# A selective-scan tower: the output bias moved to VectorE, low halves behind the statistics, sums between the o products, weight copies spread

### What is the reference?

```python
def _block(x, g, bt, Wi, bi, cw, cb, wd, bd_, wB, bB_, wC, bC_, wo, bo):
    h = _layernorm(x, g, bt)
    uv = h @ Wi.T + bi
    u, v = (uv[..., :D], uv[..., D:])
    uc = _dwconv_causal(u, cw, cb)                 # 4 taps
    delta = jax.nn.softplus(uc @ wd.T + bd_)
    Bm = uc @ wB.T + bB_
    Cm = uc @ wC.T + bC_
    y = _selective_scan(uc, delta, Bm, Cm)         # h = h*exp(-delta) + uc*Bm; y = sum(h*Cm)
    y = y * jax.nn.sigmoid(v)
    return x + (y @ wo.T + bo)
```

### What was edited?

VectorE adds bout itself, just ahead of the X update, in place of GpSimd. VectorE makes the low halves of h (dve_hlo) after the statistics and ahead of inp and the scan, in place of ahead of the X update (but in the first and the seventeenth round). TensorE makes the sums of tiles 2 and 3 between the o products of tiles 1 and 2, in place of behind all four. ScalarE's high copies of the next weights are spread over three rounds and stand ahead of dec.

```diff
--- before.py
+++ after.py
@@ -323,17 +323,12 @@
                 pl.wait_ge(s["dv_uclo"], 2 * i + 2)
 
             for i in range(STEPS):
-                c, l, p = i % NC, i // NC, i % 2
                 if i:
                     low_gate(i)
                     low_conv(i)
                 else:
                     low_conv(i)
                     low_gate(i)
-                pl.wait_ge(s["ac_xn"], TPC * (i + 1))
-                pl.wait_ge(s["dw_b"], 16 * (i // NC + 1))
-                xx = X[:, TPC * c:TPC * (c + 1), :]
-                pl.tensor_tensor(xx, xx, bout[:].unsqueeze(1).broadcast_to([P, TPC, D]), ALU.add).then_inc(s["bou"], 1)
             def clamp(a):
 
                 f, e = fg[:, a % 2, :, 1:], eqk[:, a % 2]
@@ -557,6 +552,12 @@
                     if i >= 2:
                         ac.wait_ge(s["pe_c"], 2 * (i - 1))
                     ac.copy(uchi[:, p], uc[:, p]).then_inc(s["ac_uchi"], 1)
+                if c == 2 and l + 1 < LAYERS:
+                    act_w(ac, "u", l + 1)
+                if c == 3 and l + 1 < LAYERS:
+                    act_w(ac, "z", l + 1)
+                if c == 0 and 1 <= l < LAYERS:
+                    act_w(ac, "o", l)
                 if i == STEPS + 1:
                     act_exps(ac, 1)
                 if 1 <= i <= STEPS:
@@ -568,11 +569,6 @@
                         r = slice(P - PH[h], P)
                         ac.activation(dec[0:PH[h], h, :, 1:], MM[0 if h else 3][r, :].rearrange("p (b s) -> p b s", b=BPC),
                                       ACT.Sigmoid, bias=pc[r, k // NC, h, BD:BD + 1], scale=-1.0).then_inc(s["ac_dec"], 1)
-                if c == 2 and l + 1 < LAYERS:
-                    act_w(ac, "u", l + 1)
-                    act_w(ac, "z", l + 1)
-                if c == 3 and l + 1 < LAYERS:
-                    act_w(ac, "o", l + 1)
                 if i <= STEPS:
                     act_ln(ac, i + 2)
                 if i == 0:
@@ -798,7 +794,7 @@
                             o = uc[r, p, h, :].rearrange("p (b s) -> p b s", b=BPC)
                             dv.scalar_tensor_tensor(out=o, in0=u[r, p, h, :, k:k + S], scalar=pc[r, l, h, W1 + k - 1:W1 + k],
                                                     in1=o, op0=ALU.mult, op1=ALU.add).then_inc(s["dv_conv"], 1)
-                if i <= STEPS:
+                if i == 0 or i == STEPS:
                     dve_hlo(dv, i + 1)
                 if i == 0:
                     dv.wait_ge(s["pl_f"], 6)
@@ -813,6 +809,10 @@
                 if 2 <= i:
                     k = i - 2
                     kc = k % NC
+                    dv.wait_ge(s["ac_xn"], TPC * (k + 1))
+                    dv.wait_ge(s["dw_b"], 16 * (k // NC + 1))
+                    xx = X[:, TPC * kc:TPC * (kc + 1), :]
+                    dv.tensor_tensor(xx, xx, bout[:].unsqueeze(1).broadcast_to([P, TPC, D]), ALU.add).then_inc(s["bou"], 1)
                     dv.wait_ge(s["ac_y"], k + 1)
                     dv.wait_ge(s["bou"], k + 1)
                     for t in range(TPC):
@@ -822,6 +822,8 @@
                                                 in1=xx, op0=ALU.mult, op1=ALU.add).then_inc(s["dv_x"], 1)
                 if i:
                     dve_ln(dv, i + 2)
+                if 0 < i < STEPS:
+                    dve_hlo(dv, i + 1)
                 if 1 <= i <= STEPS:
                     k = i - 1
                     if k == 0:
@@ -955,13 +957,14 @@
                     pe.wait_ge(s["dv_sglo"], 2 * (k + 1))
                     pe.wait_ge(s["lo_wo"], k // NC + 1)
                     for t in range(TPC):
+                        if t == 2:
+                            sums((2, 3)).then_inc(s["pe_y"], 1)
                         if k >= 1 and t % 2 == 0:
                             pe.wait_ge(s["dv_x"], TPC * (k - 1) + t + 2)
                         r = five(pe, OP[t // 2][:, (t % 2) * D:(t % 2 + 1) * D], whi["o"][k // NC % 2], wlo["o"][k // NC % 2], slice(0, D),
                                  sghi[:, k % 3], sglo[:, k % 3], slice(t * P, (t + 1) * P), rows=True)
                         if t % 2:
                             r.then_inc(s["pe_o"], 1)
-                    sums((2, 3)).then_inc(s["pe_y"], 1)
                 if i == STEPS + 1:
                     pe_keys(pe, 1)
                 if 1 <= i <= STEPS:
```

### What did one profiled run look like?

The page is one execution under the profiler, slowest core; times in us unless marked ns, Lnnn a source line. Parts: engine busy times, 40 slices in busy tenths (PEclk is TensorE's granted clock), DMA queues, the critical chain, the costliest instruction groups (busy, mean ns, idle before and its releaser), DMA issues.

```text
span 711.2 us, 11513 instructions
## 1 busy us (share of the span) xinstructions
PE 621.2 (87%) x4068; PEld 536.0 (75%) x4068; DVE 451.2 (63%) x1067; ACT 373.1 (52%) x944; POOL 286.9 (40%) x286
## 2 busy tenths in 40 slices
PE   1468999999999999888767886888999999999997
PEld 1347877877888787777766785657777899999996
DVE  6698999898899988466756555354757233333333
ACT  1766756766776665355546777344565322222220
POOL 6876677666567666254743222121000011111110
PEclk9978999999999999798988999899999999999999
DMA  5600010002000000000002000243200399999973
GB/s 126 172 0 2 1 62 11 1 2 73 1 1 7 1 0 1 1 1 0 1 1 67 1 1 1 67 133 151 94 2 1 124 288 330 311 327 309 322 229 106
DMA packets 24065, 59.21 MB, mean 83 GB/s; under 512 B 5496, under 2 KB 13040, under 8 KB 24008
## 3 DMA queue, kind: packets, MB, share of 16 engines
q1 hardware_dynamic: 19616, 53.70, 23.3%
q0 software_dynamic: 4128, 4.57, 2.9%
q10 hardware_dynamic: 264, 0.20, 0.1%
HBM read 53.70 MB, written 1.57 MB: 78 GB/s over the span
## 4 chain that ended last, share of the span: by engine, by line
PE 61%; DVE 15%; ACT 9%; issue 7%; POOL 6%; DMA 2%; SPq 0%; DVEq 0%; ACTq 0%; POOLq 0%
PE mm L184 14%; PE mm L1776 8%; PE op L1794 7%; PE op L184 6%; PE mm L1782 5%; PE mm L949 4%; DVE uc L799 4%; ACT xn L395 2%; PE tp L896 2%; PE op L1762 2%; PE op L1764 2%; POOL nb L268 1%; DVE hs L843 1%; DVE sl2T L1599 1%; PE mm L1689 1%
## 5 line engine op out<-in xcount | busy, mean ns | idle before, releaser
L1620 DVE SCALAR_TENSOR_TENSOR ac<-mm,b1b,gl 128x128 f32<-128x128 f32 x128 | 36.1, 344 | 92.1 <-ACT gl L1487 92.1
L1390 POOL DMA_DIRECT2D oall<-osb x30 | 20.8, 693 | 181.8 <-DVE osb L1612 181.8
L799 DVE SCALAR_TENSOR_TENSOR uc<-u,pc,uc 128x512 f32<-128x512 f32 (+1 forms) x96 | 77.3, 819 | 18.9 <-ACT uc L530 16.6
L1487 ACT ACTIVATE gl<-mm,b1b 128x128 f32<-128x128 f32 x128 | 36.5, 368 | 97.7 <-PE mm L1782 97.7
L184 PE MATMUL mm<-uchi,whi_z 128*128 128x512 f32 (+1 forms) x160 | 66.9, 418 | 5.0 <-ACT dec L569 5.0
L395 ACT ACTIVATE xn<-X,nb,rs 128x192 f32<-128x192 f32 x80 | 37.3, 538 | 58.2 <-POOL nb L268 58.1
L184 PE MATMUL mm<-uchi,wlo_z 128*128 128x512 f32 (+1 forms) x160 | 64.2, 401 | 0.0
L1776 PE MATMUL mm<-sl2T,w1b 128*128 128x128 f32 x512 | 62.5, 275 | 0.0
L1776 PEld LDWEIGHTS mm<-sl2T,w1b 128*128 128x128 f32 x512 | 61.2, 192 | 0.2
L1794 PE MATMUL op<-w2b,ac 128*128 128x192 f32 x256 | 50.2, 339 | 0.2 <-DVE ac L1620 0.2
L306 POOL TENSOR_TENSOR sglo<-sig,sghi 128x512 fp32r<-128x512 f32 x16 | 23.7, 1479 | 65.5 <-ACT sghi L545 65.4
(11 more groups left out here) (283 smaller groups left out, 1694.7 us busy)
## 6 DMA issues: line engine op xcount, KB each, us to landing
w1b<-w SPq DMA_DIRECT2D x32, 768.0 KB, 8.1
w2b<-w SPq DMA_DIRECT2D x32, 384.0 KB, 4.7
wsl<-wsl SPq DMA_DIRECT2D x8, 576.0 KB
b2b<-b SPq DMA_DIRECT2D x32, 96.0 KB, 6.2
oall<-osb POOLq DMA_DIRECT2D x30, 96.0 KB, 7.2
wst_z<-wz SPq DMA_DIRECT2D x4, 576.0 KB, 5.3
wst_u<-wu SPq DMA_DIRECT2D x4, 384.0 KB, 3.5
out<-X SPq DMA_DIRECT2D x8, 192.0 KB, 2.3
```

The lines of the kernel that those rows point to most:

```text
L799: dv.scalar_tensor_tensor(out=o, in0=u[r, p, h, :, k:k + S], scalar=pc[r, l, h, W1 + k - 1:W1 + k], in1=o, op0=ALU.mult, op1=ALU.add).then ...
L1487: ac.activation(gl[:, n % 2, c, :], MM[2 * (n % 2) + 1][:, c * P:(c + 1) * P], ACT.Gelu_apprx_tanh, bias=b1b[:, k, HID // P + c:HID // P + ...
L1620: dv.scalar_tensor_tensor(out=ac2[:, n % 2, c, :], in0=MM[2 * (n % 2)][:, c * P:(c + 1) * P], scalar=b1b[:, k, c:c + 1], in1=gl[:, n % 2, ...
```

### How long did it take before?

| | |
|---|---|
| median of 3 runs | 713.18 us (705.61 to 715.25) |
| profiled execution, its own time | 712.98 us |
| its span | 711.2 us |
| TensorE (PE) busy | 621.2 us, 87% |
| VectorE (DVE) busy | 451.2 us, 63% |
| ScalarE (ACT) busy | 373.1 us, 52% |
| GpSimd (POOL) busy | 286.9 us, 40% |
| granted TensorE clock, mean | 0.962 |

### Did it help?

New time over old: 1.0433, so slower.

| | before | after |
|---|---|---|
| median | 713.32 us (705.61 to 715.25, 4 runs) | 742.0 us (740.39 to 746.29, 4 runs) |
| ratio of the means | | 1.0433, 95% interval 1.0343 to 1.0523 |
| profiled execution, its span | 711.2 us | 744.5 us |
| last scan of the tower starts at | 301.0 us | 331.9 us |

Slower, by 28.7 us, and 30.9 us of the 33.3 us between the two spans are there when the last scan of the tower starts.

A forecast was written before the change was run, and what follows sets the result against it. The prediction took TensorE as the tower's bound. Thirteen steps without bias gain near 10 us, three bias steps lose 5 to 6 us, about 4 us net: 709 us, range 702 to 715.

The forecast's parts named there:

- TensorE bounds the tower: In the tower from 132 to 196 us: TensorE is the bound, busy 61.58 of 64 us against VectorE's 57.43.
- The bout add breaks even: On VectorE: the add costs about 0.95 us and saves 0.85 us on the first conv tap, so VectorE breaks even.
- xn comes 1.8 us earlier: In the chain to xn: nb on GpSimd no longer meets VectorE's scan, so xn comes some 1.8 us earlier.
- A step without a bias gains 0.6 to 1.0 us: Tower steps where no next-layer bias is written: each gains 0.6 to 1.0 us, 13 of them near 10 us.
- A new bias stall of 2.3 us: Third chunk of layers 0 to 2: TensorE waits near 2.3 us for hlo; three bias steps lose 5 to 6 us.
- The sums' place changes only when work is done: TensorE's sums of tiles 2 and 3 between o products: only the time of the work changes; no gain or loss given.
- The strongest way to slower: VectorE, 1 us longer per step, becomes the bound and each bias stall costs 3 us: 722 us; slower by over 2%: 0.03.

### Why was the prediction wrong?

The forecast was 709 us, in a range of 702 to 715, with a chance of 0.03 for slower by over 2%. Measured: 742.0 us, slower by 4.3%.

The main cause is the move of the low halves of h behind the statistics. With this move alone the kernel before took 736.2 us, 24.1 us more than the 712.1 us beside it. At the third chunk of layers 0 to 2 TensorE may write the bias of the next layer only after VectorE has read the bank of h, and VectorE now reads it behind the X update and the statistics: three waits of 3.0 us, and in or behind each the granted clock of TensorE goes from 1.00 to 0.50 (2.4 to 1.2 GHz) for 10 to 14 us. With the halves put back ahead in these three rounds alone the changed kernel took 727.4 us. With 20 products of no use put into each of these waits, in the changed kernel with the sums put back behind the o products, the clock stayed at 1.00 behind them and the time fell from 734.5 to 729.5 us, although TensorE came on 1.5 us later each time. The Trainium skill says in "TensorE: Matmul & The Clock Gate", "What's actually happening", that a block sets TensorE's clock to half or full rate by how busy the engine has been. The stretches at 0.50 behind the waits agree. The falls in or just behind the second block of sums show that the busy share of the profile does not tell it: TensorE had no gap there, and with the sums alone moved it was busy 4.00 of 4.00 us from 134 us on at a mean clock of 0.57.

Step by step, each step of the forecast and then what was measured:

- TensorE bounds the tower, since it is busy 61.6 of 64 us. This fell. With bout and the weight copies alone moved, the clock at 1.00 and TensorE's own work unchanged, the kernel took 720.6 us. Its step is a loop without TensorE: X update, statistics, nb, xn, u, six taps, low halves, bout, X update, 16.70 us around. The loop of before took 15.6 us where GpSimd's add met nothing, just above TensorE's own work of about 15 us (it is busy 15.1 us in such a step), so both looked full. The wait of TensorE for xn (9.8 us) was read as the size of the loss; it was the sign of the loop.
- The bout add breaks even, 0.95 us against a tap of 1.62 us in place of 0.76. The 0.95 was right (a median of 0.94 measured; 1.04 us with bout and the weight copies alone moved). The return was sized from one round: over 14 rounds with bout and the weight copies alone moved the taps and scans took 4.9 us less (61.6 and 32.2 us in place of 64.2 and 34.5), against 14.5 us of new adds. The add put 1.1 us into a loop that bounds.
- xn comes 1.8 us earlier, as nb no longer meets the scan. The mechanism held: the median of nb went from 1736 to 200 ns, and with the low halves alone moved TensorE waited for xn 0.8 us in place of 9.8. The Trainium skill's "SBUF — State Buffer", "SBUF: two separate sides", has a VectorE operation with two SBUF inputs and a GpSimd operation that reads SBUF exclude each other. The 1.9 us that nb took beside the scan agree, and so does what followed: GpSimd's low parts of sigmoid(v) and uc now met taps and scan, which rose from 778 to 831 ns and from 2466 to 2627 ns in the changed kernel with the sums put back and the halves put back ahead in the bias rounds. There VectorE was busy 219 of 230 us and the kernel took 722.7 us, at full clock. The gain went into VectorE as the new bound, with a step of 16.3 us where the forecast had near 15.
- A step without a bias gains 0.6 to 1.0 us. This did not come. With the low halves alone moved, the two rounds of a layer away from the bias took 32.6 us in place of 32.0; in the last layer a round gained 0.3 to 0.4 us. TensorE now also waited for inp, which VectorE makes behind the halves, up to 1.6 us there and 2.2 us in the changed kernel with the sums put back, where the clock fell for 3.4 us behind each of three such waits.
- A new bias stall of 2.3 us, the three bias steps losing 5 to 6 us in all. The wait was sized a little low (3.0 us; in the changed kernel 2.9, 1.4 and 1.4, as there TensorE already ran at half clock when it came to the second and third). The price of the clock behind it was put at nothing. That was the largest error: with the halves alone moved the three bias rounds and the three behind them took 25 us longer.
- The sums' place changes only when work is done. This fell. Moved alone the sums made the kernel 11.6 us slower, 723.5 us, with a fall of the clock in their second block, or up to 0.3 us behind it, in every second step. In the changed kernel they are worth 7.5 us (734.5 us with them back).
- The strongest way to slower, VectorE as the bound plus 3 us per stall, 722 us, named two of the mechanisms and again left the clock out; its 722 us are 713 and three times 3 us, with nothing for a step that grows. The chance of slower was far too small.

The parts do not add up: alone the low halves cost 24.1, the sums 11.6, bout with the weight copies 8.6 us, 44 in all, together 28.7. The clock's part does nearly add up: an estimate of the time lost to a clock below 1.00 between 40 and 340 us, from the granted clock in slices of 2 us, gives 13.1 us before, 28.4, 26.8 and 13.4 us with the three parts alone, 29 us of growth in all, and 40.2 us in the changed kernel, 27 us of growth. So the rest must overlap. The waits for the low halves are 9.1 us alone and 5.6 in the changed kernel, those for xn 21.1 us with bout and the weight copies alone and 9.9 in the changed kernel. That a TensorE at half clock hides them is an inference; no run tests it.

What stays open: why some waits of 2.2 us for inp are followed by a short fall of the clock and others are not, and how the 8.6 us divide between bout and the weight copies. The loop holds bout and no weight copy, and grew by bout's 1.1 us; the copies alone were not run. The runs of one kernel also spread, by 10 us in some cases, so differences under 5 us between two kernels are not read as causes.

### What carries over to other kernels?

Before an operation is moved later on its engine, look for everyone who waits for its semaphore, also in rounds that come once a layer; here three waits of 3 us on TensorE cost 24 us, more than half of it by the clock. That an engine has 96% busy time beside another with 90% is no proof that it bounds: follow one loop from an instruction to its next instance and add the pieces. One-column matmuls are busy time, and here the clock came down in them as in a wait, so try not to put blocks of them close after each other.

### What did the runs show of the hardware?

The granted clock of TensorE fell from 1.00 to 0.50 with no gap in its instructions, in a second block of eight one-column matmuls 1.2 us behind the first, or up to 0.3 us behind that block, in every second step (the sums alone moved, 723.5 us); with the same two blocks 2.4 us apart, in the kernel before, it did not fall between 60 and 288 us. A 128x512 matmul started every 0.43 us at the clock of 0.50 in place of every 0.235. An operation on four elements a row took 0.20 us on GpSimd beside VectorE's inp, and 1.9 us beside its scan.
